# A DLRM tower with ten one-hot features, a [group][feature][sample] layout of embeddings, whole-bank Gram copies and one unrolled order

### What is the reference?

```python
e = jnp.stack([tbl_0[ids[:, 0]], ..., tbl_26[ids[:, 26]]], axis=1)   # [2048, 27, 128]
z = jnp.einsum('bnd,bmd->bnm', e, e)[:, i, j]        # i, j = triu_indices(27, k=1)
h = jnp.concatenate([z.reshape(2048, 351), dense_ctx], axis=1)       # [2048, 367]
h = jnp.maximum(h @ W_top1 + b_top1, 0.0)            # [2048, 512]
h = jnp.maximum(h @ W_top2 + b_top2, 0.0)            # [2048, 256]
return h @ W_top3                                    # [2048, 1]
```

### Which lines change?

The features 21 and 23 join the one-hot ones for all units, so 17 are gathered. The embeddings of a tile lie as [group of four samples][feature][sample], so that a Gram operand is contiguous; samples are dealt to groups by `sample_of`. ScalarE copies a whole bank of four Gram products at once, and twelve transfers a tile pick the diagonals, 32 samples (128 bytes) to a piece, where three took 128 samples to a piece. ScalarE makes all copies out of the transposes. Ids and dense features are laid out on the host. The tables come whole, through a ring of five; gathered rows go through a ring of 17 slots. One order (`plan`) is unrolled for all units: the Gram steps of a tile in one run, then one-hot products, transposes and dense layers spread among each other.

```diff
-ONEHOT = (4, 12, 16, 19, 22, 25, 24, 26)
-GATHERED = ((0, 1, 4), (5, 1, 4), (9, 1, 3), (13, 1, 3), (17, 3, 3), (18, 3, 2))
...
+PAIRS = ((4, 12), (16, 19), (22, 25), (24, 26), (21, 23))
+ONEHOT = tuple(f for pair in PAIRS for f in pair)
+GROUPS = (4, 4, 3, 3, 3)
...
+def spread(*parts):
+    placed = []
+    for rank, (lo, hi, items) in enumerate(parts):
+        for n, item in enumerate(items):
+            placed.append((lo + (hi - lo) * (n + 0.5) / len(items), rank, n, item))
+    return [item for _, _, _, item in sorted(placed)]
...
-    PHASE_A = steps("T0 O0 G0 G1 G2 T1 G3 Z0 G4 O1 G5 T2 G6 G7 O2 C0 T3 O3 C1 O4 T4 O5 C2 T5 O6 Z1 O7 C3")
-    PHASE_B = steps("T0 M0 M1 G0 G1 T1 M2 G2 M3 T2 G3 H0 G4 T3 M4 G5 M5 G6 T4 G7 M6 T5 H1")
...
+    def plan():
+        steps = []
+        tr = lambda t: [("T", t, q) for q in range(NT)]
+        gs = lambda t: [("G", t, s) for s in range(GS)] + [("W", t)]
+        ms = lambda i: [("M", i, m) for m in range(MS)]
+        os = lambda i, ks: [x for k in ks for x in pair_steps(i, k)]
+        for i in range(UNITS):
+            if i == 0:
+                steps += spread((0.0, 1.0, os(0, range(NP))), (0.35, 0.97, tr(0)))
+                continue
+            cut = 3 if i == 1 else 2
+            steps += gs(2 * i - 2)
+            r = 0.7 if i == 1 else 0.3
+            a = [(0.0, 1.0, os(i, range(cut))), (0.05, 0.8, tr(2 * i - 1)), (r, r + 0.01, [("R", 2 * i - 2)])]
+            if i == 1:
+                a.append((0.1, 0.6, [("V", n) for n in range(K1 + 2)]))
+            else:
+                a.append((0.02, 0.98, ms(i - 2)))
+            steps += spread(*a)
+            steps += gs(2 * i - 1)
+            steps += spread((0.0, 1.0, os(i, range(cut, NP))), (0.05, 0.8, tr(2 * i)),
+                            (0.3, 0.31, [("R", 2 * i - 1)]), (0.75, 0.85, [("S", 2 * i - 2), ("S", 2 * i - 1)]))
+        last = TILES - 1
+        steps += gs(last - 1) + spread((0.0, 1.0, ms(UNITS - 2)), (0.05, 1.0, tr(last)), (0.3, 0.31, [("R", last - 1)]))
+        steps += [("S", last - 1)] + gs(last) + [("R", last), ("S", last)] + ms(UNITS - 1)
+        return steps
...
+        big = sb("big", [P, (ET_BUFS + 1) * QUADS * GW])
+        ET = [big[:, n * QUADS * GW:(n + 1) * QUADS * GW].rearrange("d (n f g) -> d n f g", f=F, g=QUAD)
+              for n in range(ET_BUFS)]
+        Gs = big[0:GW, ET_BUFS * QUADS * GW:].rearrange("p (x n) -> p x n", n=QUADS)
+        raw0 = (ET_BUFS + 1) * QUADS * GW - RING * WIDE
+        assert raw0 >= 2 * QUADS * GW
+        raw = [big[0:VR, raw0 + n * WIDE:raw0 + (n + 1) * WIDE] for n in range(RING)]
...
-            def load_index(i, first=False):
-                if not first:
-                    sp.wait_ge(onehot_ready, 2 * RP * i)
-                sp.dma_start(index[:].rearrange("v k b -> v (k b)"),
-                             ids_rows[bass.ds(i, 1), :].to_broadcast([VR, NO * UB])).then_inc(index_landed, DMA)
...
+            def load_index(kk):
+                if kk >= IR:
+                    held = kk - IR
+                    sp.wait_ge(onehot_ready, o_number(held // NP, held % NP, 0) + pair_chunks[held % NP])
+                sp.dma_start(index[kk % IR][:].rearrange("v a b -> v (a b)"),
+                             ids_o[kk:kk + 1, :].to_broadcast([P, 2 * UB])).then_inc(index_landed[kk % IR], DMA)
...
+            def load_table(n):
+                if n >= RING:
+                    sp.wait_ge(low_ready, n - RING + 1)
+                src = tables[ONEHOT[n]].rearrange("(p c) d -> p (c d)", p=VR)
+                size = chunks[n] * D
+                for p0, p1 in ((0, 112), (112, VR)):
+                    sp.dma_start(raw[n % RING][p0:p1, 0:size], src[p0:p1, :]).then_inc(raw_landed[n % RING], DMA)
...
-                for i0, i1, j0, j1, wrap in BLOCKS:
-                    scratch = spread_rows[u]
-                    start = F * F - (j1 - 1 - i0 + wrap * F) * F - i0
-                    dst = bass.AP(tensor=scratch.tensor, offset=scratch.offset + start * P,
-                                  ap=[[(F - 1) * P, i1 - i0], [F * P, j1 - j0], [1, P]])
-                    sp.dma_start(dst, Gs[u][i0:i1, F - j1:F - j0, :]).then_inc(rows_landed[u], DMA)
...
+            def rows_out(t):
+                u = t % UT
+                wait_since(sp, z_landed[u], ZD * (t // UT))
+                sp.wait_ge(gs_copied, GS * (t + 1))
+                for g in range(QUAD):
+                    for i0, i1, j0, j1, wrap in BLOCKS:
+                        scratch = spread_rows[u]
+                        start = F * F - (j1 - 1 - i0 + wrap * F) * F - i0
+                        dst = bass.AP(tensor=scratch.tensor, offset=scratch.offset + start * P + g * QUADS,
+                                      ap=[[(F - 1) * P, i1 - i0], [F * P, j1 - j0], [1, QUADS]])
+                        src = Gs[QUAD * i0 + g:QUAD * (i1 - 1) + g + 1:QUAD, :, :]\
+                            .rearrange("p (j q) n -> p j q n", q=QUAD)[:, F - j1:F - j0, QUAD - 1 - g, :]
+                        sp.dma_start(dst, src).then_inc(rows_landed[u], DMA)
...
+            for n in range(TILES * NG):
+                t, f = n // NG, n % NG
+                if n >= ER:
+                    held = n - ER
+                    need = NT * (held // NG) + group_of[held % NG] + 1
+                    if need > freed:
+                        pool.wait_ge(t_done, need)
+                        pool.sem_inc(slot_free, 1)
+                        freed = need
+                pool.indirect_dma_start(
+                    E[:, n % ER, :], None, tables[GATHERED[f]],
+                    bass.IndirectOffsetOnAxis(ap=ids_sb[:, t, f:f + 1], axis=0),
+                ).then_inc(gathered[t % 2][group_of[f]], DMA)
...
-                for m in range(SG):
-                    b = GROUP * (s * SG + m)
-                    stationary = ET[:, u, b:b + GROUP, :].rearrange("d b f -> d (b f)")
-                    moving = ET[:, u, b:b + GROUP, 0:F]
-                    last = pe.matmul(flat(psG[s % 2])[:, m * GROUP * F:(m + 1) * GROUP * F],
-                                     stationary, moving, start=True, stop=True)
...
+                for m in range(GQ):
+                    quad = ET[t % ET_BUFS][:, GQ * s + m, :, :].rearrange("d f g -> d (f g)")
+                    last = pe.matmul(psG[s % 2][0:GW, m * GW:(m + 1) * GW], quad, quad, start=True, stop=True)
...
-            dst = ET[:, u, :, f0:f0 + step * (count - 1) + 1:step].rearrange("d p f -> d f p")
-            copy(dst, psT[q % 2][:, 0:count, :]).then_inc(done, 1)
...
-            for g in range(GROUP):
-                block = flat(psG[s % 2])[QP * g:QP * g + F, g * F:]
-                src = bass.AP(tensor=block.tensor, offset=block.offset + F - 1,
-                              ap=[list(block.ap[0]), [GROUP * F, SG], [-1, F]])
-                dst = Gs[u][:, :, s * SG * GROUP:(s + 1) * SG * GROUP]\
-                    .rearrange("i j (n c) -> i n j c", c=GROUP)[:, :, :, g]
-                last = act.copy(dst, src)
...
+            def make_onehot(n):
+                if n >= len(ONEHOTS):
+                    return
+                i, k, c = ONEHOTS[n]
+                kk = NP * i + k
+                if c == 0:
+                    dve.wait_ge(index_landed[kk % IR], DMA * (kk // IR + 1))
+                wait_since(dve, o_done, n - OR + 1)
+                numbers = numberf[kinds.index(pair_chunks[k])]
+                dve.tensor_scalar(onehot[n % OR][:], index[kk % IR][0:VR, :, :], numbers[:, c:c + 1], None,
+                                  ALU.is_equal).then_inc(onehot_ready, 1)
...
+            def copy_t(t, q):
+                n = NT * t + q
+                act.wait_ge(t_done, n + 1)
+                wait_since(act, g_done, GS * (t - ET_BUFS + 1))
+                if t == ET_BUFS - 1 and q == 0:
+                    act.wait_ge(low_ready, len(ONEHOT))
+                to = ET[t % ET_BUFS][:, :, GROUP0[q]:GROUP0[q] + GROUPS[q], :]
+                act.copy(to.rearrange("d n f g -> d f n g"),
+                         psT[n % 2][:, 0:GROUPS[q] * P].rearrange("d (f n g) -> d f n g", f=GROUPS[q], g=QUAD))\
+                   .then_inc(t_copied, 1)
...
+            def copy_o(i, k):
+                kk = NP * i + k
+                act.wait_ge(o_done, o_number(i, k, 0) + pair_chunks[k])
+                f0 = NG + 2 * k
+                for u in range(UT):
+                    t = UT * i + u
+                    wait_since(act, g_done, GS * (t - ET_BUFS + 1))
+                    if t == ET_BUFS - 1 and k == 0:
+                        act.wait_ge(low_ready, len(ONEHOT))
+                    to = ET[t % ET_BUFS][:, :, f0:f0 + 2, :].rearrange("d n f g -> d f n g")
+                    src = psO[kk % 2][:, :].rearrange("d (f u n g) -> d f u n g", f=2, u=UT, g=QUAD)[:, :, u, :, :]
+                    act.copy(to, src).then_inc(o_copied, 1)
...
+                bank_ = psG[s % 2][0:GW, :]
```

(267 more changed lines are left out.)

493 lines of the change are left out of this document (108 added, 385 removed).

### Where does the old version spend its time?

The page is one execution under the profiler, slowest core; times in us unless marked ns, Lnnn a source line. Parts: engine busy times, 40 slices in busy tenths (PEclk is TensorE's granted clock), DMA queues, the critical chain, the costliest instruction groups (busy, mean ns, idle before and its releaser), DMA issues.

```text
span 465.7 us, 8760 instructions
## 1 busy us (share of the span) xinstructions
PE 379.8 (82%) x2924; PEld 359.1 (77%) x2924; DVE 204.1 (44%) x446; ACT 304.0 (65%) x775; POOL 323.5 (69%) x316
## 2 busy tenths in 40 slices
PE   3067485999999999999799949998899948758876
PEld 2066474899989998999699948997899948747775
DVE  4087543265356535653556333635364333501033
ACT  2234367575987598759693947669675929537953
POOL 5767757787777777777777777777777777774000
PEclk9999789899999999999999979999999979957989
DMA  6555442333133414331324131331433131421220
GB/s 116 126 147 182 143 117 61 96 76 111 53 94 82 112 50 98 76 107 51 97 64 117 50 97 51 92 95 51 97 75 106 50 97 46 97 58 34 49 46 2
DMA packets 35400, 39.24 MB, mean 84 GB/s; under 512 B 9484, under 2 KB 27084, under 8 KB 35379
## 3 DMA queue, kind: packets, MB, share of 16 engines
q0 software_dynamic: 9856, 20.20, 17.2%
q1 hardware_dynamic: 25524, 18.78, 15.7%
HBM read 33.14 MB, written 5.69 MB: 83 GB/s over the span
## 4 chain that ended last, share of the span: by engine, by line
PE 32%; POOL 20%; ACT 18%; issue 11%; DMA 11%; DVE 4%; SPq 3%; POOLq 1%; ACTq 0%; DVEq 0%
POOL E L388 20%; ACT Gs_all L608 15%; PE psM L472 9%; PE psG L495 7%; PE psO L472 6%; PE psO L502 6%; DMA Gs_all<-in_tbl 4%; PE psT L440 3%; DVE onehot L648 2%; DMA E<-in_tbl,idx 2%; DMA index<-ids_rows 1%; DMA ids_rows<-idsT 1%; ACT ET L592 1%; SPq L282 1%; DMA spread_rows<-Gs_all 1%
## 5 line engine op out<-in xcount | busy, mean ns | idle before, releaser
L388 POOL DMA_INDIRECT E<-in_tbl,idx x266 | 276.0, 1038 | 84.1 <-issue 76.5
L608 ACT COPY Gs_all<-psG 27x108 f32<-27x108 f32 x512 | 173.5, 339 | 47.6 <-PE psG L495 40.9
L495 PE MATMUL psG<-ET 128*128 128x108 f32 x1024 | 141.2, 285 | 16.4 <-ACT Gs_all L608 15.7
L495 PEld LDWEIGHTS psG<-ET 128*128 128x128 f32 x1024 | 127.6, 197 | 26.9 <-ACT Gs_all L608 24.1
L648 DVE TENSOR_SCALAR onehot<-index,numberf 125x512 fp32r<-125x512 f16 x262 | 111.0, 485 | 47.6 <-PE psM L472 24.8
L472 PE MATMUL psO<-onehot,high 125*128 125x256 f32 x256 | 71.5, 311 | 19.5 <-DVE onehot L648 19.5
L440 PE MATMUL psT<-ident,E 128*128 128x128 f32 x304 | 52.6, 288 | 30.0 <-DMA E<-in_tbl,idx 24.0
L472 PE MATMUL psM<-onehot,high 125*128 125x256 f32 x268 | 71.0, 301 | 6.3 <-DVE onehot L648 6.0
L472 PEld LDWEIGHTS psO<-onehot,high 125*128 125x128 f32 x256 | 54.2, 212 | 20.5 <-DVE onehot L648 20.5
L472 PE MATMUL psO<-onehot,low 125*128 125x256 f32 x256 | 68.9, 301 | 0.0
L472 PE MATMUL psM<-onehot,low 125*128 125x256 f32 x268 | 68.3, 290 | 0.0
(11 more groups left out here) (41 smaller groups left out, 201.8 us busy)
## 6 DMA issues: line engine op xcount, KB each, us to landing
E<-in_tbl,idx POOLq DMA_INDIRECT x270, 2.5
index<-ids_rows SPq DMA_DIRECT2D x8, 500.0 KB
Gs_all<-in_tbl SPq DMA_DIRECT2D x12, 250.0 KB
spread_rows<-Gs_all SPq DMA_DIRECT2D x16, 182.0 KB
whole<-spread_rows SPq DMA_DIRECT2D x16, 128.0 KB
spread_rows<-Gs_all SPq DMA_DIRECT2D x16, 84.5 KB
Gs_all<-in_tbl SPq DMA_DIRECT2D x4, 312.5 KB
spread_rows<-Gs_all SPq DMA_DIRECT2D x16, 78.0 KB
```

What stands on the lines that cost most here:

```text
L388: pool.indirect_dma_start(E[:, slot_of[f], :], None, tables[f], bass.IndirectOffsetOnAxis(ap=tile_ids[:, f:f + 1], axis=0),).then_inc(gath ...
L495: last = pe.matmul(flat(psG[s % 2])[:, m * GROUP * F:(m + 1) * GROUP * F], stationary, moving, start=True, stop=True)
L608: last = act.copy(dst, src)
```

### What were the times without the change?

| | |
|---|---|
| median of 3 runs | 467.96 us (466.67 to 468.57) |
| profiled execution: its own time, the span | 465.7 us |
| TensorE busy | 379.8 us (82%), 2924 records |
| GpSimd busy | 323.5 us (69%) |
| ScalarE busy | 304.0 us (65%) |
| VectorE busy | 204.1 us (44%) |

### What was predicted before the run?

The prediction took TensorE, in place of GpSimd, to bound the kernel: 55 us to the first Gram step, 365 us of records, 11 us of gaps and some 18 us at the end make 449 us, 8 in 10 between 433 and 478.

### What happened to the run time?

Slower: a run takes 6.9% more time than it did.

The kernel became slower: 501.38 us (median of 4 runs, 495.26 to 502.16) against 468.26 us, a ratio of 1.069 with a 95% interval of 1.063 to 1.076. The profiled execution took 501.63 us, its span is 499.8 us.

A forecast was written before the change was run, and what follows sets the result against it.

The forecast's parts named there:

- the bound would move from GpSimd (38 gathers a unit) to TensorE (404 records): Steady middle: GpSimd falls from 51 to 46 us a unit, TensorE rises from 44 to 48.5; a unit gains some 2 us.
- The forecast of 48.5 us a unit: Steady middle: TensorE's time for a unit's 404 records, after 40 more for one-hot products and 4 fewer transposes.
- ScalarE's copies would be no hindrance: Gram runs: four copies of 0.339 us become one of 0.7 to 0.95 us, against 0.96 us of TensorE work.
- the first Gram step would come near 55 us: Kernel start: ids come laid out and five whole tables are in flight, so Gram steps begin near 55 us.
- the term "3% of gaps, as before (11 us)": After the first Gram step: TensorE's gaps stay at 3%, adding 11 us to 365 us for 3,039 records.
- The sum: Whole kernel: 55 us start, 365 us of TensorE records, 11 us of gaps, some 18 us at the end: 449 us.
- The way to slower that was named: Scatter: 128-byte pieces each cost what 512-byte ones did, 3.95 us becomes 16, total 480 us; slower overall had chance 0.18.
- 18 us of idle way for the last tile: Kernel end: the last tile's way through memory and splits leaves some 18 us idle, its scatter now in smaller pieces.

### Why the prediction failed

The main cause of the slowdown is ten microseconds of issues a tile on SyncE together with the order of work behind them, not TensorE's work and not how fast the transfers move their data. The diagonals are scattered by twelve transfers a tile; each occupies SyncE's sequencer for 0.798 us, so 10.1 us a tile. Two things wait behind them: the load of the ids for the unit's last one-hot pair, and the way of the Gram rows to memory and back, whose split stands in ScalarE's and VectorE's order ahead of one-hot matrices. Through the first TensorE runs dry for about 5 us in a unit and then works for some 4 us at half its clock; with that load alone moved ahead, the rows' way still left it dry for about 3.5 us (481.1 us). With both moved in the order, and all transfers kept, the kernel took 443.3 us instead of 501.4, 5.0% less than before. And with the order left as it was, but each transfer reading neighbouring partitions and not every fourth (so other rows than the diagonals' reach the dense layers), an issue took 0.398 us and the kernel 437.2 us. So it takes both, the long issues and the order: without either one the change is a gain.

Point by point:

- That the bound would move from GpSimd (38 gathers a unit) to TensorE (404 records): right, once the waits are gone. With both moved TensorE was busy for 49.13 of 50 us in the middle, at full clock. The forecast of 48.5 us a unit was a little high; it measured 46.7.
- That ScalarE's copies would be no hindrance: right. One of 432 elements was put at 0.7 to 0.95 us and took 0.519.
- That the first Gram step would come near 55 us: right; it came at 50.9 us (63.7 before).
- The failed step is the term "3% of gaps, as before (11 us)". It carried the gaps over from a kernel whose order of transfers was another one, and from its two fullest stretches: from 266 to 313 us TensorE was busy in before for 39.67 of 47 us. Measured: from the first Gram step to the end of the last, the same 2,973 records took 418.4 us, and 362.4 with the two waits moved, 56 of the 58 us between the kernels. Of these, 48 are in six units (2,425 records in 328.4 against 280.4 us). Most of the rest is in the second unit: there ScalarE waited 5.8 us for the reloaded rows, ahead of copies that a Gram run needed, and the wait is gone where the split stands later.
- The sum counted the work of TensorE, GpSimd and ScalarE, but not the time of SyncE, although the change quadruples its scatter transfers. In the trace of before an issue has a median of 0.42 us, so even at that twelve meant 5 us a tile, where three had taken 2.6 (issues of the scatter, ns min/median/max, first and last start):

```profile
L341 SPq DMA_DIRECT2D spread_rows<-Gs_all x48: 307/421/1879, 80.4 to 443.3; - x48
```

  That alone would not have told the outcome: with issues of that length the kernel took 437.2 us. That an issue doubles when it reads every fourth partition was in no trace of before.
- The way to slower that was named (pieces of 128 bytes, four times as many, each as dear as one of 512) had the right transfers and the wrong cost. Near the end of the kernel the rows had landed 2.05 us after the last of the twelve issues; and the kernel before with its three transfers cut into twelve of such pieces took 0.998 (0.995 to 1.001) of its time. The Trainium skill (DMA: Bandwidth & Descriptors, Specifications) puts the size for full rate at 512 bytes; no run here shows time lost to a lower rate.
- The end: 18 us of idle way for the last tile were put in; it was 16, between the last Gram step (469.3) and the dense layers (485.2), ten of them the twelve issues.

Two costs of the same kind were left with both waits moved: in the second unit the weights' loads stand behind the first scatter, and TensorE did nothing from 67.0 to 77.7 us; and the last tile still has its ten microseconds of issues. With three transfers a tile, which did not pick the diagonals, both shrink too (the last tile's idle way from 16 to 8.7 us), and the kernel took 425.05 us. A kernel that picks the diagonals and has neither cost was not tried.

### What carries over to other kernels?

Count the issuing engine like any other: transfers times the time of an issue, per unit of work, with that time taken from transfers of the same shape, since here it went from 0.398 to 0.798 us by the source partitions alone. Then ask for each transfer behind a burst who waits for it and how much it had in hand. A change that multiplies transfers should put the loads with the earliest reader ahead of the burst, and the readers of the burst's own data as late in their order as they can stand. And when one wait is moved out of the way, look in the new trace for the next that hung on the same cause before giving the cause up: here the first took off 20 us and the second 38.

### What did the runs show of the hardware?

- An issue on SyncE took 0.398 us (medians) where the 13 or 14 source partitions of a transfer lay in a run and 0.798 where every fourth was read, with the same pieces, counts and places in memory; putting the pieces elsewhere in memory changed it to 0.782. Three transfers of 52 or 56 partitions, with four times the pieces each, took some 2.0 us together, of which the first took 0.33. In the kernel before the three of a tile took 0.31, 0.42 and 1.80 us, and the one that moved most was the shortest. Why a step between partitions doubles an issue, and what made the third of before long, was not tried. The Trainium skill (DMA: Bandwidth & Descriptors, Issuing engines are not separate DMA queues) calls the sequencer's time "usually small relative to the DMA itself"; here twelve issues took 10.1 us and the last one's data landed 2.05 us later (2.04 to 4.02 us with the index load moved ahead), so the measurement decides for this case.
- ScalarE's copies became faster by where they write: 128x512 took 1.069 us into single floats 128 bytes apart (before) and 0.592 us into runs of four (after), 128x256 0.65 to 0.68 and 0.376. This agrees with the 16-byte lines that the Trainium skill gives for SBUF (SBUF — State Buffer, Door 1: The DMA port swizzle). Reading PSUM 432 bytes apart did not show in the Gram copies: 0.519 us for 432 elements, where the line through 0.481 for 384 and 0.592 for 512 with adjacent reads gives 0.52.
